# Block builder of a graph network kernel: one of three multiplies of each part on GpSimd instead of VectorE

**Trace summary.** The page is one execution under the profiler, slowest core; times in us unless marked ns, Lnnn a source line. Parts: engine busy times, 40 slices in busy tenths (PEclk is TensorE's granted clock), DMA queues, the critical chain, the costliest instruction groups (busy, mean ns, idle before and its releaser), DMA issues.

```text
span 3207.0 us, 45810 instructions
## 1 busy us (share of the span) xinstructions
PE 2116.2 (66%) x15178; PEld 1609.1 (50%) x15253; DVE 1998.9 (62%) x3088; ACT 549.7 (17%) x1109; POOL 1059.1 (33%) x984
## 2 busy tenths in 40 slices
PE   0416881799999789979995777773027777434673
PEld 0411221688878689943334666662026666334452
DVE  6789995899888710040106999999825555312574
ACT  0000001344445324410001222220030000000000
POOL 1014002400000000000004777774777777777000
PEclk9555885899999869989997999997559999855685
DMA  2034321233333515557762111210363342122310
GB/s 73 1 79 110 120 94 25 82 160 160 150 130 160 220 67 187 193 190 291 266 253 51 52 52 28 92 48 18 114 199 80 110 120 83 20 53 74 62 45 10
DMA packets 130791, 346.36 MB, mean 108 GB/s; under 512 B 52088, under 2 KB 54051, under 8 KB 122629
## 3 DMA queue, kind: packets, MB, share of 16 engines
q1 hardware_dynamic: 62101, 169.08, 15.0%
q10 hardware_dynamic: 36560, 141.07, 12.2%
q0 software_dynamic: 32032, 34.94, 5.5%
HBM read 219.96 MB, written 124.90 MB: 108 GB/s over the span
## 4 chain that ended last, share of the span: by engine, by line
PE 30%; DVE 26%; POOL 19%; issue 14%; DVEq 3%; DMA 1%; ACT 1%; POOLq 0%; ACTq 0%
POOL ring L666 16%; PE PS L1206 8%; DVE big L1806 5%; PE PS L1170 4%; PE PS L1241 3%; DVE big L1926 3%; PE PS L1178 2%; PE PS L1231 2%; PE PS L1053 2%; PE PS L1047 2%; DVE big L1920 2%; DVE s_ring L1655 1%; DVE arena L2001 1%; DVE big L1802 1%; DVE s_ring L1649 1%
## 5 line engine op out<-in xcount | busy, mean ns | idle before, releaser
L666 POOL DMA_INDIRECT ring<-d_h,idx_lin x784 | 831.0, 1060 | 845.4 <-DMA d_h<-Hn 557.4
L1286 PE MATMUL PS<-arena,s_ring 128*128 x1968 | 306.3, 283 | 52.1 <-DVE big L1978 22.8
L1286 PEld LDWEIGHTS PS<-arena,s_ring 128*128 128x128 f32 x1968 | 317.7, 213 | 22.2 <-issue 0.4
L1806 DVE TENSOR_TENSOR big<-big,qa 128x900 bf16<-128x900 bf16 x525 | 297.0, 622 | 0.0
L1102 PE MATMUL PS<-big,qa 128*128 128x225 bf16 x1050 | 262.4, 266 | 38.3 <-DVE big L1806 37.7
L1206 PE MATMUL PS<-big,arena 125*64 125x500 f32 (+1 forms) x700 | 270.4, 546 | 25.8 <-DVEq L1341 25.8
L1978 DVE TENSOR_TENSOR big<-big,PS 128x512 f32 x123 | 84.6, 688 | 317.0 <-PE PS L1286 315.1
L1105 PE MATMUL PS<-big,qa 128*128 128x150 bf16 x2100 | 268.8, 233 | 0.0
L1241 PE MATMUL PS<-big,arena 125*128 125x200 bf16 x2352 | 239.8, 252 | 0.4 <-ACT arena L893 0.4
L1231 PE MATMUL PS<-big 128*125 128x128 bf16 x784 | 132.9, 293 | 129.2 <-DVE big L1920 125.0
L1241 PEld LDWEIGHTS PS<-big,arena 125*128 125x128 bf16 x2352 | 214.4, 104 | 1.7 <-issue 0.6
(11 more groups left out here) (446 smaller groups left out, 3547.4 us busy)
## 6 DMA issues: line engine op xcount, KB each, us to landing
big<-d_blk SPq DMA_DIRECT2D x24, 2000.0 KB, 7.5
d_blk<-big ACTq DMA_DIRECT2D x13, 3125.0 KB, 9.2
big<-d_blk SPq DMA_DIRECT2D x25, 1562.5 KB, 6.3
d_blk<-arena ACTq DMA_DIRECT2D x12, 3125.0 KB, 9.2
big<-d_blk SPq DMA_DIRECT2D x12, 2250.0 KB, 8.1
d_stash<-ring SPq DMA_DIRECT2D x98, 256.0 KB
arena<-d_stash ACTq DMA_DIRECT2D x98, 256.0 KB, 2.7
ring<-d_h,idx_lin POOLq DMA_INDIRECT x784
```

What stands on the lines that cost most here:

```text
L666: pool.indirect_dma_start(ring[:, HALF * h + s, :], None, table, bass.IndirectOffsetOnAxis(ap=idx_lin[:, CH * i + s:CH * i + s + 1], axis= ...
L1286: mm = nc.tensor.matmul(PS[:, bass.ds(place[s] + j % SUMS * BANK, D)], marks[:, j % 2, s, :], arena[:, bass.ds(at[s], D)], start=False, st ...
L1806: last = v_.tensor_tensor(pair_c(half, p, 1, 6, 1), pair_c(half, p, 0, 6, 0), at_wa[:, :, :, bass.ds(k + 2 * p, 2)], ALU.mult)
```

**Old kernel.**

| what | value |
|---|---|
| median of three runs | 3212.98 us |
| profiled execution, its own time | 3208.75 us |
| span of the profiled execution | 3207.0 us |
| mean granted clock of TensorE | 0.835 of full speed |
| busy share of the span: TensorE, VectorE, ScalarE, GpSimd | 66%, 62%, 17%, 33% |
| first and last start of a multiply of the builder (L1806) | 576.8 and 1093.1 us |
| mean of one such multiply, 525 in all | 622 ns |
| from 800 to 900 us, busy: TensorE, VectorE, ScalarE, GpSimd | 93.47, 89.90, 49.85, 0.00 us |
| granted clock of TensorE from 800 to 900 us | 1.00 of full speed |

**Task.**

```python
h = jnp.maximum(_layernorm(x, axis=-1), 0.0)
x = x + _L0_gnn_ref(h, ...)      # agg = segment_sum(a[:, None] * h[src], dst), a = softmax over the edges of a node
h = jnp.maximum(_layernorm(x, axis=-1), 0.0)
x = x + _L1_gnn_ref(h, ...)      # aggr = segment_sum(h[col] @ W_msg + b_msg, row)
h = jnp.maximum(_layernorm(x, axis=-1), 0.0)
x = x + _L2_gnn_ref(h, ...)      # twice: segment_sum(h_norm[src] * w[:, None], dst)
h = jnp.maximum(_layernorm(x, axis=-1), 0.0)
x = x + _L3_gnn_ref(h, ...)      # attention with eight heads over the edges
```

**Modification.** The third multiply of each part, of the last pair of steps, is taken from VectorE and given to GpSimd, which waits for the column one-hots (`hot_ready`) and then signals a new semaphore, `last_ready`; TensorE waits for both before the products of a part. In GpSimd's program the 175 multiplies stand behind the gathers of the weight sums and ahead of the gathers of `dst16`, which waited for `tab_ready` before. To free a semaphore, the store of the targets (`d_dst`) is counted on `codes_out`, whose waits (7 stores before, 8 now) are raised in all places.

```diff
...
-            sp.dma_start(d_dst.rearrange("(p c) k -> p (c k)", p=P), junk[:, 0:C]).then_inc(S["dst_out"], 16)
+            sp.dma_start(d_dst.rearrange("(p c) k -> p (c k)", p=P), junk[:, 0:C]).then_inc(S["codes_out"], 16)
...
@@ -694,12 +694,27 @@
             for g in range(DG):
                 pool.indirect_dma_start(arow[:, g * P:(g + 1) * P], None, d_al0,
                                         bass.IndirectOffsetOnAxis(ap=tk5_i[:, g:g + 1], axis=0)).then_inc(S["arows_in"], 16)
-            pool.wait_ge(S["codes_out"], 16 * 7)
+            pool.wait_ge(S["codes_out"], 16 * 8)
             pool.wait_ge(S["tri_in"], 1)
             node_rows(d_wsum, free(norm[:, 0:1], [[1, NB], [1, 1]]), last_i)
 
+            def part_last(i, c):
+
+                half, k = c % 2, of_part(i, c, QB)
+                pool.wait_ge(S["hot_ready"], of_part(i, c) + 1)
+                nc.gpsimd.tensor_tensor(pair_c(half, QP - 1, 1, 6, 1), pair_c(half, QP - 1, 0, 6, 0),
+                                        free(wa_tab[:, 0:1], [[DP, 6], [0, CW], [1, DP]])[:, :, :, bass.ds(k + 2 * (QP - 1), 2)],
+                                        ALU.mult).then_inc(S["last_ready"], 1)
+
+            pool.wait_ge(S["dense_ready"], 1)
+            for p in range(PARTS):
+                part_last(None, p)
+            with pool.Fori(0, NB // 2) as i:
+                for p in range(2 * PARTS):
+                    part_last(i, PARTS + p)
+
             pool.wait_ge(S["k16_ready"], 1)
-            pool.wait_ge(S["dst_out"], 16)
+            pool.wait_ge(S["codes_out"], 16 * 8)
             pool.wait_ge(S["tab_ready"], 1)
             dst_rows = d_dst.rearrange("(t e) k -> t (e k)", e=P)
             for g in range(G16):
...
@@ -1095,6 +1110,7 @@
             def part_products(i, c):
 
                 half = c % 2
+                pe.wait_ge(S["last_ready"], of_part(i, c) + 1)
                 pe.wait_ge(S["one_ready"], of_part(i, c) + 1)
                 pe.wait_ge(S["share_sb"], of_part(i, c) + 1)
                 for s in range(QB):
@@ -1802,7 +1818,7 @@
                 v_.tensor_tensor(pairs_c(half), c_iota, pair_key[:, bass.ds(k2, QP), :, :], ALU.is_equal).then_inc(S["hot_ready"], 1)
                 v_.tensor_tensor(pairs_lo(half), lo_iota, pair_lo[:, bass.ds(k2, QP), :, :], ALU.is_equal)
                 v.wait_ge(S["hot_ready"], of_part(i, c) + 1)
-                for p in range(QP):
+                for p in range(QP - 1):
                     last = v_.tensor_tensor(pair_c(half, p, 1, 6, 1), pair_c(half, p, 0, 6, 0), at_wa[:, :, :, bass.ds(k + 2 * p, 2)], ALU.mult)
                 last.then_inc(S["one_ready"], 1)
 
```

More of the change, by code:

```diff
@@ L437, in gnn_four_layers @@
             look_mm look_used look_sum blk_used ct_tr ct_sb ct_used
-            rows_in_src srcf_ready lin_tr lin_sb dst_out start_out r16_in r16_tr k16_ready k16_tr k16_sb tab16_out
+            rows_in_src srcf_ready lin_tr lin_sb last_ready start_out r16_in r16_tr k16_ready k16_tr k16_sb tab16_out
             rows16_in rows16_ready rows16_tr rows16_sb tabs_in h3_out stash_got0 stash_got1 stash_out0 stash_out1 chunk_ok
@@ L540, in _ @@
                          allow_slow_non_contiguous=True).then_inc(S["codes_out"], 16)
-            sp.wait_ge(S["codes_out"], 16 * 7)
+            sp.wait_ge(S["codes_out"], 16 * 8)
             for first, n, at, rows, to in ((0, LO_SRC, 0, HI_SRC - 1, 0), (0, N - LO_SRC * (HI_SRC - 1), LO_SRC * (HI_SRC - 1), 1, HI_SRC - 1),
@@ L765, in _ @@
             act.dma_start(free(r16_f, [[1, NW16], [1, 1]]), bass.AP(d_start.tensor, d_start.offset, [[0, 1], [TW16, NW16], [1, 1]]), allow_slow_non_contiguous=True).then_inc(S["r16_in"], 16)
-            act.wait_ge(S["codes_out"], 16 * 7)
+            act.wait_ge(S["codes_out"], 16 * 8)
             act.wait_ge(S["lk_ready"], 2)
```

**Effect.** The kernel now needs 5.7% more time.

The kernel became slower: 3392.8 us, the median of eight runs (3387.64 to 3407.17), against 3213.25 us before (eight runs, 3204.51 to 3214.84). The ratio is 1.0569, with a 95% interval from 1.0551 to 1.0587. The profiled execution took 3386.3 us, with a span of 3384.6 us, 177.6 us more than before.

The account below looks back on a forecast made before the run. TensorE and VectorE were taken as nearly tied in the block builder. Taking turns plus 270 to 305 us, hidden multiplies minus 45, late start some 25: together about plus 260, so 3470 us, range 3300 to 3570.

Parts of the forecast that it names:

- the two engines would take turns: Block builder: VectorE operations reading two SBUF operands and GpSimd's multiply alternate, 4.0 to 4.2 us a part against 2.46.
- VectorE's relief is worth little: Block builder products: TensorE's waits for VectorE's multiplies, 20.2 us, are the most that freeing VectorE can return.
- The GpSimd multiply takes 2.1 us: Third multiply of each part, 900 elements on GpSimd: some 2.3 ns an element, estimated from MEMSET and AFFINE_SELECT rows.
- A part grows by 1.55 to 1.75 us: Builder's 175 parts: taking turns with handing over lengthens each against 2.46 us, 270 to 305 us in all.
- 45 us hide in the gaps of the overflow work: VectorE's overflow gaps in the builder: some multiplies hide there, by estimate 2 us in each of 24 blocks, minus 45.
- The first parts start some 25 us late: Builder start: GpSimd's gathers ahead end at 602.2 us, while TensorE's first product was at 578.76.
- Nothing later gives anything back: Behind the builder: the loss of about 260 us stays whole to the end.
- strongest other side: Builder: engines undisturbed, 2.1 us fits the period, 20 us return, late start half absorbed: 3203 us; faster by over 0.2%: 0.09.

**Why the prediction was right, and where its terms were off.**

The main cause is that VectorE stands still while GpSimd multiplies. The prediction said that the two engines would take turns, and they do: beside a GpSimd multiply a VectorE multiply of 128 x 900 took 2.12 us instead of 0.62. So a part loses 1.50 us to save the 0.54 us by which a third multiply lengthens VectorE's row (1.70 us for three, 1.16 for two), and in the steady run of the builder it takes 3.35 us instead of mostly 2.38. The proof is a kernel in which VectorE kept all its work and GpSimd multiplied zeros into a scratch that nobody waits for: there too the first multiply of each part took 2.12 us, and the kernel took 3474.31 us against 3209.27. With the GpSimd multiply replaced by two memsets, which only write, the longest VectorE multiply took 627 ns and the kernel 3214.91 us. A memset is another operation as well, so that the reads alone decide fits these runs and is not isolated by them.

The Trainium skill, "SBUF — State Buffer", section "Who interferes with whom", states that a VectorE instruction with two SBUF inputs contends with a GpSimd instruction that reads SBUF, and not with one that only writes. The traces agree on both sides: 2.12 us beside the multiply, 0.62 beside the memsets. No run here tried a VectorE instruction with one SBUF input beside the multiply.

Point by point:

- VectorE's relief is worth little, since TensorE is nearly as busy: right. The forecast took TensorE's 20.2 us of waits as the most to be had. With the third multiply left out in 168 parts and nothing put on GpSimd, the kernel gained 22 us of the some 90 us that VectorE saved.
- The GpSimd multiply takes 2.1 us, worked out from a memset and an affine select: too much. Alone it takes 1.68 us (two in 3.37 us), and 1.85 us where it starts while VectorE still writes the place one-hots. Only 1.50 us are lost to VectorE, as the first 0.2 to 0.3 us of the recorded time overlap with those one-hots.
- A part grows by 1.55 to 1.75 us, 270 to 305 us in all: this is the term that was off most. The 3.35 us of a part are VectorE's own 1.85 us (the distance of two parts where the third multiply was left out and VectorE set the pace) and the 1.50 us that it stands still. The forecast had charged the whole GpSimd multiply at 2.1 us and up to 0.2 us of handing over; only 1.50 us are in the period. It also compared with 2.46 us, the distance of two parts that were further apart than most. Over one block of seven parts, in which VectorE stood idle at times before and no longer does, a part grew by 0.81 us, so that 175 parts make some 142 us.
- 45 us hide in the gaps of the overflow work: wrong, with the other sign. The overflow work of the same block takes 3.95 us instead of 2.96, mainly as VectorE waits 1.66 us there for TensorE's sums instead of 0.74; over 25 blocks it adds some 22 us. GpSimd's multiply follows VectorE's one-hots of the same part, so it has nothing to do in those gaps: it stood idle for 5.47 us at one of them.
- The first parts start some 25 us late, behind GpSimd's gathers: right. TensorE's first product came 23.15 us later. With the gathers moved behind the multiplies it came 21.8 us sooner again, and the time fell from 3392.8 to 3377.0 us.
- Nothing later gives anything back: wrong by a little. The builder's last products start 187.9 us later than before (1283.7 against 1095.8), by the 142 and 22 us above and the late start of 23; the span grew by 177.6 us. Of the 10 us between, 7 lie in the stage of the count blocks behind the builder, which took 211.5 us against 218.3. In that stage's first 40 us the mean granted clock of TensorE was 0.95 of full speed, against 0.77 before. TensorE was busy without a break and at half speed, 1.2 GHz, both from 1340 to 1352 us after the change and from 1152 to 1175 us before it; full speed, 2.4 GHz, was granted some 2 us into the stage after the change and not yet 6 to 11 us into it before. Why it rose sooner stays open.

The forecast of 3470 us was 77 us above the measured 3392.8 us, inside the range of 3300 to 3570. The direction and its cause were forecast; that the number came this near is in part luck, as the part was charged some 130 to 160 us too much and the gaps were credited 45 us where they cost 22. The forecast's strongest other side, engines that do not disturb each other, was put at 3203 us. The kernel with memsets, which comes near to that, took 3214.91 us: TensorE's first product came 23.5 us later than before, and its last in the builder still 10.9 us later, so the relief of VectorE made up only about half of the late start.

**What to carry to other kernels.**

Before an elementwise operation is moved from VectorE to GpSimd, see what VectorE does at that moment: if its instructions read two SBUF operands and the operation reads SBUF too, the two may take turns, as they did here, where 1.50 us were paid to save 0.54. Measure first what the relief can bring at all, by leaving the operation out (22 us here), and look what stands ahead of it in the new engine's program. Write-only work, a memset, ran beside VectorE's multiplies in this kernel without slowing them.

**What was not expected of the hardware.**

In these traces a blocked instruction is recorded as busy, not as waiting: VectorE's busy time rose from 1998.9 to 2158.4 us with 175 instructions fewer. What gives the wait away is the mean of one shape, 1360 ns where it was 622, and the longest duration, 2132 ns beside a median of 623.

GpSimd's multiply was faster than the 2.1 us estimated for two inputs: 1.68 us alone for 900 bf16 elements, 1.9 ns an element. The Trainium skill, "GPSIMD Engine Reference", section "Elementwise — side-by-side cycle accounting", gives 4497 ns for an add of 2048 fp32 elements; by estimate from that page 900 would take 1.98 us, so the measured number is lower here, in bf16.
